# Four-layer graph network: gathers of a step wait for the rows of the step two back

## What was changed

In `rows_of`, which issues the gathers of step s of layer l, GpSimd now also waits, from s = 2 on, until all rows of step s - 2 of the same layer have landed.

```diff
@@ -1136,6 +1136,8 @@
             t = ORDER[s]
             if s >= 8:
                 wait_used(e, l, s - 8, SLOTS[ORDER[s - 8]] - 1)
+            if s >= 2:
+                wait_gather(e, l, s - 2)
             for k in range(SLOTS[t]):
                 old = BEFORE[l, s, k]
                 if old is not None:
```

## The program it belongs to

```python
# layer l = 0..3
h = jnp.maximum(_layernorm(x), 0.0)
x = x + layer(h, adj, ...)
# layer 0: relu(concat(h @ W_self + b, ((adj > 0) @ h / deg) @ W_nb + b) @ W_comb + b)
# layer 1: 8 heads; layer 2: 4 heads, then elu; layer 3: 1 head:
Wh = h @ W
e = leaky_relu(f_src[:, None] + f_dst[None, :], 0.2)     # f = Wh . a
attn = softmax(where(adj > 0, e, -9e15), axis=-1)
out = attn @ Wh
```

## Where the time went without the edit

| what | value |
|---|---|
| median of three runs | 1118.9 us (1116.98 to 1119.14) |
| span of the profiled execution | 1245.1 us |
| TensorE | 880.5 us busy, 71% |
| VectorE (DVE) | 777.1 us busy, 62% |
| ScalarE (ACT) | 427.0 us busy, 34% |
| GpSimd (POOL) | 634.6 us busy, 51% |
| GpSimd's indirect gathers, L1143 | 476 of them, 498.0 us busy, 1046 ns each |
| DMA queue of those gathers | 157.18 MB, 44.2% of the 16 engines' span |
| granted TensorE clock, mean | 0.868 |

### One profiled run, no edit

The page is one execution under the profiler, slowest core; times in us unless marked ns, Lnnn a source line. Parts: engine busy times, 40 slices in busy tenths (PEclk is TensorE's granted clock), DMA queues, the critical chain, the costliest instruction groups (busy, mean ns, idle before and its releaser), DMA issues. The chain is left out here.

```text
span 1245.1 us, 11275 instructions
## 1 busy us (share of the span) xinstructions
PE 880.5 (71%) x2786; PEld 486.0 (39%) x2786; DVE 777.1 (62%) x2327; ACT 427.0 (34%) x1277; POOL 634.6 (51%) x636
## 2 busy tenths in 40 slices
PE   1989789983733666875599989527889935756665
PEld 0344344331223555652366545314544422322322
DVE  4999968533135466924379988237998823545774
ACT  3678773100112233431244434225664430100100
POOL 4007014767157374517466660465667136766772
PEclk9989989995867798997799999867998956887967
DMA  9999989487268485727477760475778246665661
GB/s 366 402 388 332 409 298 304 119 260 208 96 213 266 142 236 188 234 80 223 140 209 212 200 198 35 123 212 164 206 215 220 89 114 179 192 184 164 194 187 71
DMA packets 87599, 257.49 MB, mean 207 GB/s; under 512 B 18694, under 2 KB 22182, under 8 KB 83433
## 3 DMA queue, kind: packets, MB, share of 16 engines
q0 software_dynamic: 46896, 157.18, 44.2%
q1 hardware_dynamic: 33116, 85.89, 18.7%
q10 hardware_dynamic: 7516, 13.63, 3.1%
HBM read 209.81 MB, written 53.66 MB: 212 GB/s over the span
## 5 line engine op out<-in xcount | busy, mean ns | idle before, releaser
L1143 POOL DMA_INDIRECT arena<-T,arena x476 | 498.0, 1046 | 330.5 <-issue 129.3
L747 PE MATMUL psum<-arena 128*128 128x264 f32 (+1 forms) x832 | 220.8, 412 | 79.0 <-ACT arena L866 48.3
L771 PE MATMUL psum<-arena,misc 128*128 128x512 f32 x408 | 211.6, 640 | 49.5 <-issue 25.7
L747 PEld LDWEIGHTS psum<-arena 128*128 128x128 f32 (+1 forms) x832 | 164.4, 202 | 150.3 <-ACT arena L866 63.2
L1522 DVE TENSOR_TENSOR arena<-arena 128x512 f32<-128x512 f32 x238 | 157.5, 689 | 5.6 <-remote 2.6
L819 PE MATMUL psum<-arena 128*128 128x512 f32 (+1 forms) x208 | 119.8, 729 | 54.9 <-ACT arena L863 29.9
L670 PE MATMUL psum<-misc,arena 128*128 128x128 f32 (+1 forms) x520 | 85.2, 289 | 90.3 <-ACT arena L850 46.5
L709 PE MATMUL psum<-arena 128*128 128x512 f32 (+1 forms) x208 | 102.4, 638 | 31.5 <-ACT arena L897 18.4
L771 PEld LDWEIGHTS psum<-arena,misc 128*128 128x128 f32 x408 | 76.6, 203 | 121.5 <-issue 91.0
L670 PEld LDWEIGHTS psum<-misc,arena 128*128 128x128 f32 (+1 forms) x520 | 65.2, 148 | 131.6 <-ACT arena L850 56.8
L1309 DVE FIND_INDEX8 arena<-arena 128x8 uint32<-128x674 f16 x130 | 108.9, 855 | 0.0
(11 more groups left out here) (143 smaller groups left out, 986.0 us busy)
## 6 DMA issues: line engine op xcount, KB each, us to landing
arena<-in_adj SPq DMA_DIRECT2D x25, 1663.5 KB, 11.9
T<-arena SPq DMA_DIRECT2D x75, 260.0 KB
arena<-T,arena POOLq DMA_INDIRECT x476
T<-arena ACTq DMA_DIRECT2D x25, 256.0 KB, 10.5
XV<-in_x SPq DMA_DIRECT2D x1, 6400.0 KB
XV<-arena ACTq DMA_DIRECT2D x25, 256.0 KB
PW<-arena POOLq DMA_DIRECT2D x5, 1024.0 KB, 27.4
arena<-in_x SPq DMA_DIRECT2D x1, 3072.0 KB, 18.6
```

What stands on the lines that cost most here:

```text
L747: last = e.matmul(p_wh[0:n, a, :], ht[:, k, 0:n], WL[l][:, k, a, :], start=k == 0, stop=k == 3)
L771: e.matmul(p_num[s % 3].rearrange("p (a o) -> p a o", a=2), ident, halves(GB[:, BASE[l, s] + of[n][0], :])[:, :, 0:HALF], start=n == 0, st ...
L1143: e.indirect_dma_start(GB[:, BASE[l, s] + k, 0:ROW], None, dr["T"][l], bass.IndirectOffsetOnAxis(ap=(IDP if l else IDX)[:, t, k:k + 1], ax ...
```

## Expected

The prediction took compute, not gathers, to set the pace. With nothing on layer 0 and 0.5 us on each of layers 1 to 3, 1118.9 + 3 x 0.5 = 1120.4 us; range 1112 to 1128 us, eight times in ten.

## Measured

Change in run time: +1.0%.

| kernel | median, us | lowest to highest |
|---|---|---|
| before | 1118.9 | 1116.98 to 1119.34 |
| after | 1131.3 | 1126.14 to 1137.58 |

The ratio is 1.0105, with a 95% interval of 1.0076 to 1.0134: the change makes the kernel slower by about 12 us. The time lies outside the predicted range of 1112 to 1128 us.

A forecast was written before the change was run, and what follows sets the result against it.

The forecast's parts named there:

- Where the wait binds: Layer openings: wait binds at the four steps of two gathers, about neutral at three, free after that.
- The delay on GpSimd: GpSimd at layer openings: 2 to 3 us of delay per opening, four times, 8 to 12 us.
- the absorption: Later GpSimd stands swallow the opening delay: nothing left on layer 0, 0.5 us on each of layers 1 to 3.
- a stand of 35.6 us for the XV rows: Later in layer 0 GpSimd stands 35.6 us for the XV rows, which swallows 3 us of delay.
- 53.8 us for TensorE: Layers 1 and 2: GpSimd runs ahead until the row-buffer ring is full, then stands 53.8 us in all for TensorE.
- the rows of steps 2 and 3 of layer 1: VectorE at layer 1's opening: rows of steps 2 and 3 at most about 1 us late.
- The rival in the prediction: VectorE's tiny operations around 580: thinner gathers give back 2 to 3 us per layer, about 1112 us; faster by over 0.2%: 0.25.
- A lower clock: The delay could grow, through longer pauses of TensorE, into a lower clock; no size; slower by over 0.2%: 0.33.

## Review

### Why the prediction was wrong

The main cause, stated outright: from a layer's first gather to its last GpSimd's issue of gathers sets the pace, so the 12.3 us that it stands for landed rows at the openings reach the end nearly undiminished, and the kernel became 12.4 us slower. No later stand absorbs them: four short fills of memory on GpSimd in the middle of each layer, 13.0 us in all and without the wait, made the kernel 13.3 us slower. The time that GpSimd loses in each run, against the time that the run lost:

| what was changed | time GpSimd lost | kernel slower by |
|---|---|---|
| the full change | 12.3 us | 12.4 us |
| the wait at steps 2 to 7 only | 10.7 us | 12.7 us |
| the wait from step 8 on only | 0.8 us | 0.7 us |
| the wait in layer 0 only | 2.6 us | 3.2 us |
| the wait in layers 1 to 3 only | 8.2 us | 7.6 us |
| 3.26 us of fills before step 2 of each layer | 13.0 us | 10.3 us |
| 3.26 us of fills before step 12 of each layer | 13.0 us | 13.3 us |

For the five runs with the wait the time lost is the idle time that landed rows ended last, less 0.30 us for each time, as GpSimd stands that long before any gather.

The agreement is better than the traces warrant. The left column is of one execution, the right one of medians. In the profiled execution of the full change, 18.6 us longer than the undisturbed one (1135.4 against 1116.8 us; the wait stood there only from step 8 on), the idle time before gathers within the layers grew by 11.5 us, and the 476 gathers themselves kept GpSimd busy 5.8 us longer (503.3 against 497.5 us). All the runs in the table but the one with the wait from step 8 on have such longer gathers, by 3.5 to 6.4 us, the two with fills and no wait too. With the wait in layer 0 only they are most of what layer 0 gained between its first gather and its last: 4.7 of 5.3 us. Why they are longer stays open. So about one to one is shown for layers 1 to 3 (in the run with the wait there alone, stands of 2.6, 1.2 and 4.4 us made the layers 3.2, 1.2 and 4.6 us longer) and for the pause in mid-layer. For layer 0 it is shown only that the wait there costs about 3 us.

Point by point:

- **Where the wait binds was right.** The prediction said: at the steps of two gathers that open a layer, about neutral at three gathers, and free after. The wait from step 8 on alone took 1.0004 times the time of before, and the wait at steps 2 to 7 alone 1.0108 times. Nearly all of the standing came before steps 2, 3 and 4; where the step between had three gathers it was 0.3 us at most in the full change.
- **The delay on GpSimd was about right.** The prediction put it at 8 to 12 us over the four openings; it was 12.3 us. The openings differ more than the estimate of 2 to 3 us each: in the full change the longer stands, less 0.30 us each, are 3.8 us in layer 0, 2.6 us in layer 1, 0.9 us in layer 2 and 4.7 us in layer 3. The estimate took layer 0's landing for all four; the second gather of layers 0 to 3 landed 5.4, 6.1, 3.7 and 8.0 us after its issue began, and three issues of 1.26 us, its own and the next two, cover 3.8 us of that.
- **The step that failed is the absorption.** The prediction said that in layer 0 a stand of 35.6 us for the XV rows would swallow the delay, and that in layers 1 and 2 GpSimd runs ahead until the ring is full and then stands 53.8 us for TensorE, so that "compute, not gathers, sets the pace". It left 1.5 us of the delay. It also let the rows of steps 2 and 3 of layer 1 be at most about 1 us late; VectorE took them up 2.4 us later. Both stands belong to one unusually long execution, whose span of 1245.1 us was 11% above the timed 1118.9 us. In the undisturbed execution the first gather of XV rows in layer 0 comes after 0.76 us, and the waits for TensorE are 14.9 us in 47 times, 0.32 us each, which is the gap before any gather. There was a lead to draw on in layers 1 and 2, as VectorE waits for no rows between the opening and the step of 15 gathers; but at that step it waited 1.08 us in layer 1, and 5.00 us after a pause of 3.26 us in mid-layer, so the lead was used up there. That the profiled execution was 126 us too long was known ahead of the prediction, and its waits were read as if it were not.
- **The rival in the prediction did not occur.** It was that thinner gathers give back the gaps of over a microsecond between VectorE's tiny operations. In the undisturbed execution, with the gathers as dense as in the kernel before, the same operations follow each other with no idle time, and in all its layers no wait of VectorE for an operation of its own is left, so there was nothing to give back.
- **A lower clock is not the cause.** In their profiled executions the run with the wait only from step 8 on was granted 0.905, the full change 0.902 and the wait at steps 2 to 7 only 0.903. Where the kernel before was granted 0.903 or less it took 1116.9 to 1122.7 us, and the full change at 0.902 took 1131.3 to 1137.6 us.

By layer, from a layer's first gather to the next layer's first gather (layer 3: to the end of the span):

| layer | wait from step 8 on only | wait at steps 2 to 7 only | full change |
|---|---|---|---|
| 0 | 237.9 us | 241.4 us | 245.2 us |
| 1 | 210.3 us | 212.3 us | 212.0 us |
| 2 | 201.0 us | 202.8 us | 202.5 us |
| 3 | 216.0 us | 221.1 us | 222.2 us |

With the wait at steps 2 to 7 only, layer 3, which has the longest stand, loses 5.1 us, layer 0 3.5 us, layer 1 2.0 us and layer 2, which has the shortest stands, 1.8 us. The full change's layer 0 is about 3.9 us longer than with the wait at steps 2 to 7 only. Of that 1.7 us lie between its first gather and its last, and 2.2 us between the last and layer 1's first. That second stretch is 35.2 us in the traces of the full change, of the wait from step 8 on only and of the wait in layers 1 to 3 only, and 33.0 us in the other four of the table above; what decides between the two stays open. Open too is why the fills before step 2 cost 10.3 us and those before step 12 13.3 us. Their profiled executions, 1129.3 and 1129.9 us, differ too little to show it; layer 0, for one, is 238.5 us with the fills at the opening and 241.6 us with those in the middle, and the gathers in it keep GpSimd busy for 128.8 and 131.8 us, but layer 2 is 206.5 and 203.3 us.

That GpSimd sets the pace can't be seen from busy shares. In the undisturbed execution it is busy for 57% of the span, VectorE for 69% and TensorE for 77%:

```profile
PE 854.9 (77%) x2786; PEld 474.7 (43%) x2786; DVE 774.0 (69%) x2327; ACT 427.1 (38%) x1277; POOL 633.2 (57%) x636
```

Inside the layers it is no clearer: from layer 1's first gather to its last TensorE is busy for 90%, VectorE for 82% and GpSimd for 77%. A hint is the row of slices. At a gather of 0.95 us every 1.26 us GpSimd's share is 0.75, and the slices stand at 7 for as long as it hardly stops:

```profile
POOL 5003401667777776237777710777776057777771
```

In the profile of before the same row wavers between 1 and 7. The Trainium skill, in "Perfetto Trace Analysis", section "Identifying the Most-Contended Engine", takes the engine with the highest occupancy as the one to optimize first, and judges TensorE by its share of peak and its weight loads, not by its matmul time. By occupancy, with the weight loads for TensorE, it would be VectorE with 69%, ahead of GpSimd with 57% and the weight loads with 43%. Here the measurement decides otherwise: the two pauses show that time on GpSimd counts. The same page's section "What 'DMA-bound' means" names as one case that the track of the issuing sequencer is solid with DMA slices. That agrees with GpSimd's gathers here, save for the 0.31 us between them.

### What to carry to other kernels

Before any wait in a trace is read as slack, compare the span of the profiled execution with the timed runs: when it is longer by more than the change is worth, its idle times may not exist in the runs that count. Where the gaps before an engine's operations are all the same (here 0.30 us), the engine has no slack of its own, whatever its busy share. Whether a delay on it reaches the end is then told by a pause of known length put into it: here 13.0 us in mid-layer cost 13.3 us. A wait that holds the pacing engine until earlier work has landed costs the part of the landing's latency that the work in between doesn't cover; here that is at steps behind one of two gathers, and from step 8 on, with three gathers or more, it cost nothing measurable.

### What the runs showed of the hardware

A gather of 128 rows of 520 floats (266 KB) took 3.3 us from issue to landing at the least, 4.2 us in the median and 8.3 us at most in the changed kernel. The longest is the first gather of layer 3. The second one landed after 8.0 us, and with it GpSimd went on, 8.25 us after that gather's start.

```profile
DMA to landing us min/median/max: 3.3/4.2/8.3
```

The Trainium skill, in "DMA: Bandwidth & Descriptors", section "Anatomy of one DMA — SWDGE (gpsimd) path", gives a fixed part of about 2.0 us, spent mostly until the last byte is confirmed in the target memory, and a part that goes with the bytes. From its formula 266 KB would be an estimated 2.6 us. The trace has 3.3 us at the least, with others in flight, so the measured time is longer; how it splits into the two parts no run here shows.

In layer 0 of the changed kernel the first gathers of steps 2 and 4, which come after a stand for landed rows, kept GpSimd for 1.35 us instead of 0.95 us; the first gather of step 2 in layer 3 took 0.95 us after the longest stand of all. Gathers of 1.2 to 1.8 us also come without a stand: in layer 0 of the undisturbed execution 23 of the 119 took that long. What makes them long was not looked into.
